# A rebuilt opening in a time-warping alignment kernel: x normalised by halves, squares summed in PSUM, first loads on two queues

## The chip, the cores and the metric

The kernel is one program on one core of a Trainium2 chip. A core has a matrix engine (TensorE, PE in the rows), a vector engine (VectorE, DVE), a scalar engine (ScalarE, ACT), GpSimd (POOL) and a sync engine (SyncE, SP); each runs its own instruction list in order, and they meet through semaphores. Transfers are issued by SP and ACT here, each on a queue of its own, and carried by 16 DMA engines. The metric is device microseconds of one execution, as a median of runs.

## What is computed

x and the context are both 4 batches of 256 rows of 128 numbers. x is normalised row by row, and every context row is compared with every row of the normalised x of its batch (Euclidean distance, D of 256 by 256). A dynamic-programming sweep turns D into the cost R of the cheapest monotone path, a backtrack follows that path, context rows are added up along it, and the result goes through a gate into x. A mixture-of-experts block follows. The reference, cut to the part that the change touches:

```python
def _layernorm(x, axis=-1, eps=1e-05):
    m = jnp.mean(x, axis=axis, keepdims=True)
    v = jnp.var(x, axis=axis, keepdims=True)
    return (x - m) / jnp.sqrt(v + eps)
...
    def _pairwise_euclidean(a, b):
        aa = jnp.sum(a * a, axis=-1)[:, None]
        bb = jnp.sum(b * b, axis=-1)[None, :]
        ab = a @ b.T
        return jnp.sqrt(jnp.maximum(aa + bb - 2.0 * ab, 0.0))
...
    def _align_one(small, large):
        T_small, d = small.shape
        T_large = large.shape[0]
        D = _pairwise_euclidean(small, large)
        R = _dtw_cost(D)
        i_idx, j_idx, valid = _backtrack(R, T_small, T_large)
        contrib = small[i_idx] * valid[:, None].astype(small.dtype)
        expanded = jnp.zeros((T_large, d), dtype=small.dtype).at[j_idx].add(contrib)
        return expanded
...
x = x + jnp.tanh(g_xattn[0]) * _L0_xattn_ref(ctx_1024, _layernorm(x, axis=-1))
```

## The kernel before

The order on each engine is the order in which the code is written; nothing reorders it. The 1024 tokens of x lie as 8 tiles of 128 partitions by 128 columns: tile n holds half h = n // 4 of the rows of batch b = n % 4. The opening has these steps, by the lines of the kernel before:

1. SP loads x in one transfer (L315), then the constants c32 (L316; an identity matrix for turning tiles is in them) and the gates; ACT loads ctxT, the context turned to 128 partitions by 1024 columns (L400). PE runs 14 warm-up products meanwhile (L868), POOL and DVE fill buffers.
2. DVE takes mean and variance of the 8 tiles (`moments`, L549, L553, L557), ACT the root (L405), DVE the reciprocal (L562) and the 8 tiles xn (`normed`, L564).
3. PE turns 4 tiles of xn into bank 0 (L877), sums the squares of the context over the partitions by two products with a matrix of ones into banks 6 and 7 (L880), turns the other 4 tiles into bank 1 (L891), and forms 8 products of xnT with ctxT, the dots, in banks 2 to 5 (`dots`, L886). ACT squares ctxT (L407), sums the squares of each token (`token_squares`, L414, with a read of the accumulator after each), copies the turned tiles to xnT (L419) and the summed squares to ctxsum (L422).
4. DVE makes each of the 8 tiles of squared distances in two instructions: minus twice the dot plus ctxsum (L581), then plus the token's own sum bb, and not below zero (L588). ACT takes the roots (L426), SP stores each pair of tiles to dist_dram (L322).
5. When all four stores have landed, SP loads the distances back into Dk, in a skewed layout in which every lane of the sweep has its column (L330): four loads of the first 64 steps (lanes_in_first), one for each batch, then four of the rest.
6. ACT copies the first steps of Dk to Dring (L432), and DVE begins the sweep: 286 steps, each a scan (L603), a minimum (L611), a shuffle (L616) and a row of masks (L623).

From step 6 on nothing is touched by the change: sweep, backtrack through masks, alignment, experts, output. The weights are loaded on SP's queue behind step 5 and used far later.

Of the kernel before, what the change touches and what calls it, by code (L numbers as in the profile page):

```python
# [23 lines left out]
P = 128  # L24
# [76 lines left out]
def build(nc, x_tok, ctx_t, ctx_blk, gates, w_gate, w_up, w_down, w_router, w_a1, b_a1, w_a2, b_a2,  # L101
# [4 lines left out]
    with ExitStack() as stack:  # L106
# [3 lines left out]
        def sem(name):  # L110
            return stack.enter_context(nc.semaphore(name))
# [52 lines left out]
        ctxsum = sb("ctxsum", [P, BATCH * ROWS])  # L164
        sq_junk = sb("sq_junk", [P, DIM])
# [54 lines left out]
        x_in, ctx_in, c32_in, c16_in, ctxb_in = map(sem, ("x_in", "ctx_in", "c32_in", "c16_in", "ctxb_in"))  # L220
# [5 lines left out]
        bb_ready, xnT_psum, xnT_ready, ctxsq_ready = map(sem, ("bb_ready", "xnT_psum", "xnT_ready", "ctxsq_ready"))  # L226
        ctxsum_psum, ctxsum_ready, act_step = map(sem, ("ctxsum_psum", "ctxsum_ready", "act_step"))
        warm_clear, crossed = sem("warm_clear"), sem("crossed")
# [85 lines left out]
        def _(sp):  # L314
            sp.dma_start(x[:], x_tok).then_inc(x_in, 16)  # L315
# [12 lines left out]
            for part in range(2):  # L328
                for b in (0, 2, 1, 3):
                    sp.dma_start(*lanes_load(part, b)).then_inc(lanes_in[part], 16)  # L330
# [68 lines left out]
        def _(sc):  # L399
# [4 lines left out]
            sc.wait_ge(var_ready, 1)  # L404
            nc.scalar.activation(std[:], var[:], ACT.Sqrt).then_inc(std_ready, 1)  # L405
            sc.wait_ge(ctx_in, 16)
            nc.scalar.activation(ctxsq[:], ctxT[:], ACT.Square).then_inc(ctxsq_ready, 1)  # L407

            def token_squares(h):
                for n in range(h * BATCH, (h + 1) * BATCH):  # L410
                    sc.wait_ge(xn_ready, n + 1)
                    if n:
                        sc.wait_ge(bb_ready, n)
                    nc.scalar.activation(sq_junk[:], xn[:, n, :], ACT.Square, accum_out=bb[:, n:n + 1]).then_inc(bb_ready, 1)  # L414

            token_squares(0)
            for h in range(HALVES):
                sc.wait_ge(xnT_psum, BATCH * (h + 1))
                nc.scalar.activation(xnT[:, h * 512:(h + 1) * 512], bank[h][:], ACT.Copy).then_inc(xnT_ready, 1)  # L419
            for h in range(2):  # L420
                sc.wait_ge(ctxsum_psum, h + 1)
                nc.scalar.activation(ctxsum[:, h * 512:(h + 1) * 512], bank[6 + h][:], ACT.Copy).then_inc(ctxsum_ready, 1)  # L422
            token_squares(1)
# [10 lines left out]

            sc.wait_ge(lanes_in[0], 16 * BATCH)
# [101 lines left out]
        def _(dve):  # L537
# [8 lines left out]
            def moments(src, tiles, var_sem):  # L546
# [4 lines left out]
                dve.wait_ge(dve_step, steps[0])  # L551
                for n in tiles:
                    nc.vector.bn_aggr(mv[:, n, :], stats[:, n, :]).then_inc(dve_step, 1)  # L553
# [3 lines left out]
                nc.vector.tensor_scalar(var[:, own], mv[:, own, 1], 1e-5, None, ALU.add).then_inc(var_sem, 1)  # L557

# [11 lines left out]
            dve.wait_ge(x_in, 16)  # L570
            moments(x, range(TILES), var_ready)
            dve.wait_ge(std_ready, 1)
            normed(x, range(TILES), xn_ready)

            dve.wait_ge(ring_clear, 2)
            for n in range(TILES + 1):
                if n < TILES:
                    b = n % BATCH
                    dve.wait_ge(dot_psum, n // 2 * 2 + 2)
                    dve.wait_ge(ctxsum_ready, b // 2 + 1)  # L580
                    nc.vector.scalar_tensor_tensor(  # L581
                        out=DT[:, n, SKEW:SKEW + ROWS], in0=bank[2 + n // 2][:, (n % 2) * ROWS:(n % 2 + 1) * ROWS], scalar=-2.0,
                        in1=ctxsum[:, b * ROWS:(b + 1) * ROWS], op0=ALU.mult, op1=ALU.add).then_inc(crossed, 1)
                if n:
                    tile = DT[:, n - 1, SKEW:SKEW + ROWS]
                    dve.wait_ge(crossed, n)
                    dve.wait_ge(bb_ready, n)
                    nc.vector.tensor_scalar(tile, tile, bb[:, n - 1:n], 0.0, ALU.add, ALU.max).then_inc(sqdist_ready, 1)  # L588

# [132 lines left out]
            tiles0, tiles1 = range(BATCH), range(BATCH, TILES)  # L722
# [139 lines left out]
        def _(pe):  # L862
# [12 lines left out]
            for n in range(BATCH):  # L875
                pe.wait_ge(xn_ready, n + 1)
                nc.tensor.transpose(bank[0][:, n * P:(n + 1) * P], xn[:, n, :], ident).then_inc(xnT_psum, 1)  # L877
            pe.wait_ge(ctxsq_ready, 1)
            for h in range(2):
                mm(bank[6 + h][:], ones[:], ctxsq[:, h * 512:(h + 1) * 512], start=True, stop=True).then_inc(ctxsum_psum, 1)  # L880

            def dots(h):
                pe.wait_ge(xnT_ready, h + 1)
                for b in range(BATCH):
                    n = h * BATCH + b
                    mm(bank[2 + n // 2][:, (n % 2) * ROWS:(n % 2 + 1) * ROWS], xnT[:, n * P:(n + 1) * P],  # L886
                       ctxT[:, b * ROWS:(b + 1) * ROWS], start=True, stop=True).then_inc(dot_psum, 1)

            for n in range(BATCH, TILES):
                pe.wait_ge(xn_ready, n + 1)  # L890
# [237 lines left out]
```

## Time and profile before

| | us |
|---|---|
| median of three runs | 367.74 |
| lowest and highest of them | 365.59, 368.38 |
| the profiled execution | 366.2 |
| its span, first to last instruction | 363.9 |
| first scan of the sweep starts, within the span | 28.24 |

The profile shows one execution; its rows give starts and durations in microseconds from the span's start. What of the 366.2 us lies outside the span (2.3 us) has no rows. In the busy shares of a whole run the opening is hardly seen, since it is 28 us of 364: it is read from the timeline of each engine and from the chain, which follows the last instruction back to what released it at every step.

### The profile page before, as it was taken

The page shows a single profiled execution, that of the slowest core. Times are in us where ns is not written, and L with a number is a line of the kernel's source. Part 1 is how long each engine was busy: PE and PEld are TensorE (multiplying, and loading weights), DVE is VectorE, ACT ScalarE, POOL GpSimd, SP SyncE. Part 2 cuts the span into 40 slices and gives each one's busy share as a digit, 9 for nine tenths or more (in the row PEclk, how much of TensorE's full clock was granted, in tenths as well). Part 3 has the DMA queues.
Part 4 walks back from the last instruction along what each step waited for, and adds up shares of the span by engine and source line. Part 5 has one row for each costly group of instructions (what it writes and reads, how often), then busy time and mean ns, then how long its engine had stood idle before and what let it go on. Part 6 is the DMA issues. An engine that isn't in the chain of part 4 may idle for free.

```text
span 363.9 us, 3955 instructions
## 1 busy us (share of the span) xinstructions
PE 173.6 (48%) x725; PEld 114.3 (31%) x725; DVE 295.8 (81%) x1774; ACT 122.3 (34%) x233; POOL 32.4 (9%) x29
## 2 busy tenths in 40 slices
PE   5800000000000000000646159999899999999985
PEld 1600000000000000000234016467566776777763
DVE  6518999999999999999979888849667667667773
ACT  2711232222111210000432000385556555555551
POOL 5000000000000000000000000116412111011220
PEclk9855555555555555555675559998999999999996
DMA  3059900000320000301210000000000000000000
GB/s 136 0 175 306 342 18 0 1 1 0 59 44 1 0 1 6 72 10 23 28 9 0 6 0 0 2 0 1 0 2 1 0 2 0 30 2 0 1 2 29
DMA packets 23956, 11.91 MB, mean 33 GB/s; under 512 B 18732, under 2 KB 23052, under 8 KB 23820
## 3 DMA queue, kind: packets, MB, share of 16 engines
q1 hardware_dynamic: 23788, 11.14, 11.8%
q10 hardware_dynamic: 144, 0.52, 0.4%
q14 instruction: 18, 0.15, 0.1%
q8 instruction: 6, 0.10, 0.1%
HBM read 8.60 MB, written 3.01 MB: 32 GB/s over the span
## 4 chain that ended last, share of the span: by engine, by line
DVE 53%; PE 35%; ACT 4%; issue 4%; DMA 3%; SPq 1%; DVEq 0%; ACTq 0%
DVE ring L603 18%; DVE K L623 12%; DVE ring L616 11%; PE bank L964 9%; PE bank L966 8%; PE bank L965 8%; DVE junk L679 4%; PE bank L868 3%; PE bank L1044 2%; DVE lab L661 1%; DMA x<-x_tok 1%; PE bank L947 1%; DVE act L798 1%; PE bank L948 1%; DMA dist_dram<-DT 1%
## 5 line engine op out<-in xcount | busy, mean ns | idle before, releaser
L868 PE MATMUL bank<-warm_in,warm_w 128*128 128x512 f16 x69 | 21.3, 472 | 171.1 <-DVE K L623 158.4
L623 DVE TENSOR_TENSOR K<-ring 128x32 f16<-128x32 f32 x286 | 79.5, 279 | 0.0
L603 DVE TENSOR_TENSOR_SCAN ring<-ring,Dring 128x16 f32<-128x16 f32 x285 | 71.6, 251 | 1.3
L868 PEld LDWEIGHTS bank<-warm_in,warm_w 128*128 128x128 f16 x69 | 7.6, 116 | 182.5 <-issue 165.4
L798 DVE TENSOR_TENSOR act<-silu,bank 112x512 f32<-112x512 f32 x48 | 32.7, 687 | 33.1 <-ACT silu L501 33.0
L432 ACT ACTIVATE Dring<-Dk 128x128 f32<-128x128 f32 (+1 forms) x36 | 14.3, 414 | 111.8 <-DVE ring L603 103.9
L611 DVE TENSOR_TENSOR ring<-ring 128x16 f32<-128x16 f32 x285 | 50.2, 176 | 0.0
L501 ACT ACTIVATE silu<-bank 112x512 f32<-112x512 f32 x48 | 28.6, 597 | 44.0 <-PE bank L966 44.0
L616 DVE STREAM_SHUFFLE ring<-ring 128x1 f32<-128x1 f32 x285 | 43.1, 151 | 0.0
L964 PE MATMUL bank<-xT_hi,gu_hi 128*112 128x512 f32 x96 | 40.1, 418 | 0.0
L966 PE MATMUL bank<-xT_hi,gu_lo 128*112 128x512 f32 x96 | 38.2, 398 | 0.0
L965 PE MATMUL bank<-xT_lo,gu_hi 128*112 128x512 f32 x96 | 38.0, 396 | 0.0
L805 DVE TENSOR_TENSOR act_lo<-act,act_hi 112x512 fp32r<-112x512 f32 x40 | 32.1, 804 | 0.2 <-ACT act_hi L507 0.2
L507 ACT ACTIVATE act_hi<-act 112x512 fp32r<-112x512 f32 x48 | 29.9, 624 | 3.5 <-DVE act L798 3.5
L375 POOL TENSOR_TENSOR acc<-acc,scaled 128x512 f32<-128x512 f32 x12 | 15.4, 1285 | 75.6 <-DVE scaled L817 75.6
L365 POOL MEMSET actor<- 32x1024 f32 x1 | 0.9, 942 | 225.1 <-DVE x L711 225.1
L964 PE MATMUL bank<-act_hi,dn_hi 112*128 112x512 f32 x48 | 19.9, 415 | 1.4 <-ACT act_hi L507 1.4
L965 PE MATMUL bank<-act_lo,dn_hi 112*128 112x512 f32 x48 | 19.5, 406 | 0.0
L966 PE MATMUL bank<-act_hi,dn_lo 112*128 112x512 f32 x48 | 19.5, 406 | 0.0
L964 PEld LDWEIGHTS bank<-xT_hi,gu_hi 128*112 128x112 f32 x96 | 16.9, 176 | 8.3 <-issue 3.9
L966 PEld LDWEIGHTS bank<-xT_hi,gu_lo 128*112 128x112 f32 x96 | 17.0, 177 | 5.6
L965 PEld LDWEIGHTS bank<-xT_lo,gu_hi 128*112 128x112 f32 x96 | 17.1, 178 | 4.5
(143 smaller groups left out, 290.8 us busy)
## 6 DMA issues: line engine op xcount, KB each, us to landing
gu_w<-w_gate SPq DMA_DIRECT2D x1, 1344.0 KB, 8.9
gu_w<-w_up SPq DMA_DIRECT2D x1, 1344.0 KB, 12.4
dn_w<-w_down SPq DMA_DIRECT2D x1, 1344.0 KB, 16.5
dist_dram<-DT SPq DMA_DIRECT2D x4, 320.0 KB, 2.9
Dk<-dist_dram SPq DMA_DIRECT2D x4, 222.0 KB, 4.2
KT<-mask_dram SPq DMA_DIRECT2D x8, 96.0 KB, 2.7
ctxT<-ctx_t ACTq DMA_DIRECT2D x1, 512.0 KB, 4.9
x<-x_tok SPq DMA_DIRECT2D x1, 512.0 KB, 4.7
```

What stands on the lines that cost most here:

```text
L501: nc.scalar.activation(silu[:, v % 2, :], bank[v % 2][0:SUB, :], ACT.Silu).then_inc(silu_ready, 1)
L507: nc.scalar.activation(act_hi[:, v % (2 * SUBS), :], act[:, v % 2, :], ACT.Copy).then_inc(act_hi_ready, 1)
L603: nc.vector.tensor_tensor_scan(out=row[:, HALO + 1:ROW], data0=row[:, 0:LANE_COLS], data1=Dring[:, t % (D_SLOTS * GROUP), :], initial=row[ ...
L611: nc.vector.tensor_tensor(out=ring[:, t % RING, 0:LANE_COLS], in0=before[:, HALO:ROW - 1], in1=before[:, HALO + 1:ROW], op=ALU.min).then_i ...
L616: nc.vector.stream_shuffle(out=ring[:, (t + LAG) % RING, HALO:HALO + 1], in_=ring[:, t % RING, ROW - 1:ROW], mask=halo_from).then_inc(swee ...
L623: nc.vector.tensor_tensor(out=dst, in0=windows(t, HALO, 1), in1=windows(t, 0, HALO), op=ALU.is_ge)\
L798: nc.vector.tensor_tensor(out=act[:, v % 2, :], in0=silu[:, v % 2, :], in1=bank[2 + v % 2][0:SUB, :], op=ALU.mult).then_inc(act_ready, 1)
L805: nc.vector.tensor_tensor(**low_operands(v)).then_inc(act_lo_ready, 1)
L868: last = mm(bank[at][:], warm_w[:], warm_in[:], start=True, stop=True)
L964: mm(dst, w_hi, a_hi, start=start, stop=False)
L965: mm(dst, w_hi, a_lo, start=False, stop=False)
L966: return mm(dst, w_lo, a_hi, start=False, stop=stop)
```

## The change

- x is loaded by two transfers on SP's queue, one for each half of 4 tiles, each with a semaphore of its own. Variance, root, reciprocal and xn are done for 4 tiles at a time; on DVE the sums of the second half's tiles stand ahead of the first half's reciprocal, and its variance behind the first half's xn.
- The product with the matrix of ones now writes into banks 2 to 5, where the dots follow without clearing (start=False), so that PSUM holds their sum. xnT is copied with a scale of -2. Since banks 2 to 5 take both halves, the squares are summed twice: four products of 512 columns where there were two.
- A token's squares are not summed: bb is 128 (1 - 1e-5 rstd^2), from the variance, in two small DVE instructions for all 8 tiles. ACT loses `token_squares` and the copies to ctxsum; ctxT is squared in two pieces of 512 columns, ahead of the roots.
- DVE makes a tile of squared distances in one instruction, from PSUM.
- Of the four first loads into Dk, SP issues those of batches 0 and 1, and ACT those of 2 and 3, behind a wait of its own for the stores. The loads of the rest stay on SP, behind its two.

```diff
--- before.py
+++ after.py
-            sp.dma_start(x[:], x_tok).then_inc(x_in, 16)
+            for h in range(HALVES):
+                own = slice(h * BATCH, (h + 1) * BATCH)
+                sp.dma_start(x[:, own, :], x_tok[:, own, :]).then_inc(x_in[h], 16)
...
-            for part in range(2):
-                for b in (0, 2, 1, 3):
-                    sp.dma_start(*lanes_load(part, b)).then_inc(lanes_in[part], 16)
+            for b in range(BATCH // 2):
+                sp.dma_start(*lanes_load(0, b)).then_inc(lanes_in[0], 16)
+            for b in (0, 2, 1, 3):
+                sp.dma_start(*lanes_load(1, b)).then_inc(lanes_in[1], 16)
...
-            sc.wait_ge(var_ready, 1)
-            nc.scalar.activation(std[:], var[:], ACT.Sqrt).then_inc(std_ready, 1)
             sc.wait_ge(ctx_in, 16)
-            nc.scalar.activation(ctxsq[:], ctxT[:], ACT.Square).then_inc(ctxsq_ready, 1)
-
-            def token_squares(h):
-                for n in range(h * BATCH, (h + 1) * BATCH):
-                    sc.wait_ge(xn_ready, n + 1)
-                    if n:
-                        sc.wait_ge(bb_ready, n)
-                    nc.scalar.activation(sq_junk[:], xn[:, n, :], ACT.Square, accum_out=bb[:, n:n + 1]).then_inc(bb_ready, 1)
-
-            token_squares(0)
+            for j in range(2):
+                cols = slice(j * 512, (j + 1) * 512)
+                nc.scalar.activation(ctxsq[:, cols], ctxT[:, cols], ACT.Square).then_inc(ctxsq_ready, 1)
+            for h in range(HALVES):
+                own = slice(h * BATCH, (h + 1) * BATCH)
+                sc.wait_ge(var_ready, h + 1)
+                nc.scalar.activation(std[:, own], var[:, own], ACT.Sqrt).then_inc(std_ready, 1)
             for h in range(HALVES):
                 sc.wait_ge(xnT_psum, BATCH * (h + 1))
-                nc.scalar.activation(xnT[:, h * 512:(h + 1) * 512], bank[h][:], ACT.Copy).then_inc(xnT_ready, 1)
-            for h in range(2):
-                sc.wait_ge(ctxsum_psum, h + 1)
-                nc.scalar.activation(ctxsum[:, h * 512:(h + 1) * 512], bank[6 + h][:], ACT.Copy).then_inc(ctxsum_ready, 1)
-            token_squares(1)
+                nc.scalar.activation(xnT[:, h * 512:(h + 1) * 512], bank[h][:], ACT.Copy, scale=-2.0).then_inc(xnT_ready, 1)
...
+            for h in range(HALVES):
+                sc.wait_ge(dist_stored[h], 16 * BATCH // 2)
+            sc.wait_ge(cleared, 2)
+            for b in range(BATCH // 2, BATCH):
+                sc.dma_start(*lanes_load(0, b)).then_inc(lanes_in[0], 16)
...
-            def moments(src, tiles, var_sem):
+            def sums(src, tiles):
 
                 for n in tiles:
                     nc.vector.bn_stats(stats[:, n, :], src[:, n, :]).then_inc(dve_step, 1)
                 steps[0] += len(tiles)
                 dve.wait_ge(dve_step, steps[0])
+
+            def aggregate(tiles, var_sem):
...
-            dve.wait_ge(x_in, 16)
-            moments(x, range(TILES), var_ready)
+            tiles0, tiles1 = range(BATCH), range(BATCH, TILES)
+            dve.wait_ge(x_in[0], 16)
+            moments(x, tiles0, var_ready)
+            dve.wait_ge(x_in[1], 16)
+            sums(x, tiles1)
             dve.wait_ge(std_ready, 1)
-            normed(x, range(TILES), xn_ready)
+            normed(x, tiles0, xn_ready)
+            aggregate(tiles1, var_ready)
+            dve.wait_ge(std_ready, 2)
+            normed(x, tiles1, xn_ready)
+            link(nc.vector.tensor_tensor(out=bb[:], in0=rstd[:], in1=rstd[:], op=ALU.mult))
+            link(nc.vector.tensor_scalar(bb[:], bb[:], -1e-5 * DIM, float(DIM), ALU.mult, ALU.add))
 
             dve.wait_ge(ring_clear, 2)
-            for n in range(TILES + 1):
-                if n < TILES:
-                    b = n % BATCH
-                    dve.wait_ge(dot_psum, n // 2 * 2 + 2)
-                    dve.wait_ge(ctxsum_ready, b // 2 + 1)
-                    nc.vector.scalar_tensor_tensor(
-                        out=DT[:, n, SKEW:SKEW + ROWS], in0=bank[2 + n // 2][:, (n % 2) * ROWS:(n % 2 + 1) * ROWS], scalar=-2.0,
-                        in1=ctxsum[:, b * ROWS:(b + 1) * ROWS], op0=ALU.mult, op1=ALU.add).then_inc(crossed, 1)
-                if n:
-                    tile = DT[:, n - 1, SKEW:SKEW + ROWS]
-                    dve.wait_ge(crossed, n)
-                    dve.wait_ge(bb_ready, n)
-                    nc.vector.tensor_scalar(tile, tile, bb[:, n - 1:n], 0.0, ALU.add, ALU.max).then_inc(sqdist_ready, 1)
-
+            for n in range(TILES):
+                dve.wait_ge(dot_psum, n // 2 * 2 + 2)
+                nc.vector.tensor_scalar(DT[:, n, SKEW:SKEW + ROWS], bank[2 + n // 2][:, (n % 2) * ROWS:(n % 2 + 1) * ROWS],
+                                        bb[:, n:n + 1], 0.0, ALU.add, ALU.max).then_inc(sqdist_ready, 1)
...
-            for n in range(BATCH):
-                pe.wait_ge(xn_ready, n + 1)
-                nc.tensor.transpose(bank[0][:, n * P:(n + 1) * P], xn[:, n, :], ident).then_inc(xnT_psum, 1)
-            pe.wait_ge(ctxsq_ready, 1)
-            for h in range(2):
-                mm(bank[6 + h][:], ones[:], ctxsq[:, h * 512:(h + 1) * 512], start=True, stop=True).then_inc(ctxsum_psum, 1)
+            def context_squares(h):
+
+                for j in range(2):
+                    pe.wait_ge(ctxsq_ready, j + 1)
+                    mm(bank[2 + 2 * h + j][:], ones[:], ctxsq[:, j * 512:(j + 1) * 512], start=True, stop=False)
+
+            def turn_normed(h):
+
+                for b in range(BATCH):
+                    n = h * BATCH + b
+                    pe.wait_ge(xn_ready, n + 1)
+                    nc.tensor.transpose(bank[h][:, b * P:(b + 1) * P], xn[:, n, :], ident).then_inc(xnT_psum, 1)
 
             def dots(h):
+
                 pe.wait_ge(xnT_ready, h + 1)
                 for b in range(BATCH):
                     n = h * BATCH + b
                     mm(bank[2 + n // 2][:, (n % 2) * ROWS:(n % 2 + 1) * ROWS], xnT[:, n * P:(n + 1) * P],
-                       ctxT[:, b * ROWS:(b + 1) * ROWS], start=True, stop=True).then_inc(dot_psum, 1)
-
-            for n in range(BATCH, TILES):
-                pe.wait_ge(xn_ready, n + 1)
-                nc.tensor.transpose(bank[1][:, (n - BATCH) * P:(n - BATCH + 1) * P], xn[:, n, :], ident).then_inc(xnT_psum, 1)
+                       ctxT[:, b * ROWS:(b + 1) * ROWS], start=False, stop=b % 2 == 1).then_inc(dot_psum, 1)
+
+            for h in range(HALVES):
+                context_squares(h)
+                turn_normed(h)
             for h in range(HALVES):
                 dots(h)
             pe.wait_ge(gates_in, 16)
```

PE before, between the 14 warm-up products and the dots (ctxsq: squares of the context; c with xn: turning a tile):

```order
L868 MATMUL bank<-warm_in,warm_w 128x512 x13
L877 MATMUL bank<-c,xn 128x128 [waits xn_ready,c32_in,cleared]
L877 MATMUL bank<-c,xn 128x128 [waits xn_ready] x3
L880 MATMUL bank<-ctxsq,ones 128x512 [waits ctxsq_ready]
L880 MATMUL bank<-ctxsq,ones 128x512
L891 MATMUL bank<-c,xn 128x128 [waits xn_ready] x4
L886 MATMUL bank<-ctxT,xnT 128x256 [waits xnT_ready]
L886 MATMUL bank<-ctxT,xnT 128x256 x3
L886 MATMUL bank<-ctxT,xnT 128x256 [waits xnT_ready]
```

PE with the change, the same stretch:

```order
L871 MATMUL bank<-warm_in,warm_w 128x512 x13
L882 MATMUL bank<-ctxsq,ones 128x512 [waits ctxsq_ready,c32_in,cleared]
L882 MATMUL bank<-ctxsq,ones 128x512 [waits ctxsq_ready]
L889 MATMUL bank<-c,xn 128x128 [waits xn_ready] x4
L882 MATMUL bank<-ctxsq,ones 128x512 [waits ctxsq_ready] x2
L889 MATMUL bank<-c,xn 128x128 [waits xn_ready] x4
L896 MATMUL bank<-ctxT,xnT 128x256 [waits xnT_ready]
L896 MATMUL bank<-ctxT,xnT 128x256 x3
L896 MATMUL bank<-ctxT,xnT 128x256 [waits xnT_ready]
```

The squares' products have moved ahead of the turned tiles, wait for the constants in their stead, and come once for each half.

ACT before, from the load of ctxT to the first copy of Dring (lanes_in_first: the four first loads of Dk):

```order
L400 DMA ctxT<-ctx_t 128x1024
L402 ACT_TABLE_LOAD
L402 ACTIVATE std<-ones 128x8 [waits cleared]
L405 ACTIVATE std<-var 128x8 [waits var_ready,act_step]
L407 ACTIVATE ctxsq<-ctxT 128x1024 [waits ctx_in]
L414 ACTIVATE sq_junk,bb<-xn 128x128 [waits xn_ready]
L414 ACTIVATE sq_junk,bb<-xn 128x128 [waits bb_ready,xn_ready] x3
L419 ACTIVATE xnT<-bank 128x512 [waits xnT_psum] x2
L422 ACTIVATE ctxsum<-bank 128x512 [waits ctxsum_psum] x2
L414 ACTIVATE sq_junk,bb<-xn 128x128 [waits bb_ready,xn_ready] x4
L426 ACTIVATE DT<-DT 128x256 [waits sqdist_ready] x8
L432 ACTIVATE Dring<-Dk 128x16x8 [waits lanes_in_first]
```

ACT with the change, the same stretch:

```order
L402 DMA ctxT<-ctx_t 128x1024
L404 ACT_TABLE_LOAD
L404 ACTIVATE std<-ones 128x8 [waits cleared]
L409 ACTIVATE ctxsq<-ctxT 128x512 [waits ctx_in,act_step]
L409 ACTIVATE ctxsq<-ctxT 128x512
L413 ACTIVATE std<-var 128x4 [waits var_ready] x2
L416 ACTIVATE xnT<-bank 128x512 [waits xnT_psum] x2
L419 ACTIVATE DT<-DT 128x256 [waits sqdist_ready] x8
L432 DMA Dk<-dist_dram 16x16x64 [waits cleared,dist_stored_1,dist_stored_0]
L432 DMA Dk<-dist_dram 16x16x64
L425 ACTIVATE Dring<-Dk 128x16x8 [waits lanes_in_first]
```

The squares of the context have moved ahead of the roots of the variance, eight squares of tokens and two copies are gone, and two loads stand between the roots of the distances and the first copy.

## Rows read from the trace of the kernel before

**Rows 1.** The chain that ended last, 0 to 32 us: start us, us, what.
```profile
0.74 4.73 DMA x<-x_tok
...
5.49 1.66 DVE stats L549 x8
...
10.25 2.69 PE bank L880 x4
12.94 0.45 PE bank L891 x4
...
20.01 2.96 DMA dist_dram<-DT
...
23.80 0.60 SPq L330
...
25.09 2.67 DMA Dk<-dist_dram
...
28.24 0.26 DVE ring L603
```

**Rows 2.** Timeline of PE, 0 to 32 us: start, busy, line, tile, count [idle before].
```profile
1.46 5.05 PE L868 MATMUL bank<-warm_in,warm_w 128*128 128x512 f16 x14 [1.46 <-POOL warm_w L361]
9.10 1.15 PE L877 MATMUL bank<-c,xn 128*128 128x128 f32 x4 [2.58 <-DVE xn L564]
10.04 2.90 PE L880 MATMUL bank<-ctxsq,ones 128*128 128x512 f32 x4
...
13.21 3.62 PE L886 MATMUL bank<-ctxT,xnT 128*128 128x256 f32 x16
```

**Rows 3.** Stretches of 1 us: busy of PE, PEld, DVE, ACT, POOL, PEclk, DMA share, GB/s.
```profile
8.00:9.00 1.00, 0.00 (x0) 0.00 (x0) 0.62 (x4) 0.88 (x2) 0.00 (x0) 0.83 0.00 0
9.00:10.00 1.00, 0.91 (x4) 0.77 (x5) 1.00 (x5) 0.91 (x5) 0.00 (x0) 0.50 0.00 0
...
12.00:13.00 1.00, 1.00 (x5) 0.45 (x5) 0.00 (x0) 0.00 (x0) 0.00 (x0) 0.96 0.00 0
...
25.00:26.00 1.00, 0.00 (x0) 0.00 (x0) 0.00 (x0) 0.00 (x0) 0.00 (x0) 0.50 0.46 88
```

**Rows 4.** Timeline of DVE, 0 to 32 us.
```profile
7.17 0.64 DVE L553 BATCH_NORM_AGGREGATE mv<-stats 128x2 f32<-128x6 f32 x8
7.85 0.17 DVE L557 TENSOR_SCALAR var<-mv 128x8 f32<-128x8 f32 x1
...
8.60 2.14 DVE L564 TENSOR_SCALAR xn<-x,mv,rstd 128x128 f32<-128x128 f32 x8
14.64 0.76 DVE L581 SCALAR_TENSOR_TENSOR DT<-bank,ctxsum 128x256 f32<-128x256 f32 x2 [3.90 <-ACT ctxsum L422]
...
18.88 0.61 DVE L588 TENSOR_SCALAR DT<-DT,bb 128x256 f32<-128x256 f32 x2
```

**Rows 5.** Timeline of ACT, 0 to 32 us (ACTq: its DMA issues).
```profile
0.73 0.40 ACTq L400 DMA_DIRECT2D ctxT<-ctx_t  x1
...
8.23 1.04 ACT L407 ACTIVATE ctxsq<-ctxT 128x1024 f32<-128x1024 f32 x1
9.18 0.29 ACT L414 ACTIVATE sq_junk<-xn 128x128 f32<-128x128 f32 x1
...
19.26 0.72 ACT L426 ACTIVATE DT<-DT 128x256 f32<-128x256 f32 x2 [0.18 <-DVE DT L588]
```

**Rows 6.** Timeline of SP's issues, 0 to 32 us.
```profile
0.74 0.38 SPq L315 DMA_DIRECT2D x<-x_tok  x1
1.19 0.42 SPq L316 DMA_DIRECT2D c<-const  x1
...
17.39 2.98 SPq L322 DMA_DIRECT2D dist_dram<-DT  x4
```

**Rows 7.** DMA issues by tile: count, KB each, median us from issue to landing.
```profile
ctxT<-ctx_t ACTq DMA_DIRECT2D x1, 512.0 KB, 4.9
...
c<-const SPq DMA_DIRECT2D x1, 186.5 KB, 4.9
```

More of the change, by code:

```diff
@@ L163, in build @@
         ctxsq = sb("ctxsq", [P, BATCH * ROWS])
-        ctxsum = sb("ctxsum", [P, BATCH * ROWS])
-        sq_junk = sb("sq_junk", [P, DIM])
         xnT = sb("xnT", [P, TILES * P])
@@ L218, in build @@
         bank = [stack.enter_context(nc.psum_tensor(f"bank{i}", [P, 512], F32)) for i in range(8)]
-        x_in, ctx_in, c32_in, c16_in, ctxb_in = map(sem, ("x_in", "ctx_in", "c32_in", "c16_in", "ctxb_in"))
+        ctx_in, c32_in, c16_in, ctxb_in = map(sem, ("ctx_in", "c32_in", "c16_in", "ctxb_in"))
+        x_in = [sem(f"x_in_{h}") for h in range(HALVES)]
         gates_in, weights_in, router_in = map(sem, ("gates_in", "weights_in", "router_in"))
@@ L225, in build @@
         var_ready, std_ready, xn_ready = map(sem, ("var_ready", "std_ready", "xn_ready"))
-        bb_ready, xnT_psum, xnT_ready, ctxsq_ready = map(sem, ("bb_ready", "xnT_psum", "xnT_ready", "ctxsq_ready"))
-        ctxsum_psum, ctxsum_ready, act_step = map(sem, ("ctxsum_psum", "ctxsum_ready", "act_step"))
-        warm_clear, crossed = sem("warm_clear"), sem("crossed")
+        xnT_psum, xnT_ready, ctxsq_ready = map(sem, ("xnT_psum", "xnT_ready", "ctxsq_ready"))
+        act_step = sem("act_step")
+        warm_clear = sem("warm_clear")
         warm = sem("warm")
@@ L557, in moments @@
                 nc.vector.tensor_scalar(var[:, own], mv[:, own, 1], 1e-5, None, ALU.add).then_inc(var_sem, 1)
+            def moments(src, tiles, var_sem):
+                sums(src, tiles)
+                aggregate(tiles, var_sem)
             def normed(src, tiles, out_sem):
@@ L719, in low_tokens @@
                     .then_inc(xT_lo_ready, 1)
-            tiles0, tiles1 = range(BATCH), range(BATCH, TILES)
             residual(0)
```

## The prediction

> **What bounds the kernel now.** I read the chain that ended last first, in order of time, because the change touches only what lies ahead of the sweep and the sweep is one long DVE stage. The reader is to see in it that no other engine carries the start: the load of x, statistics, sums of squares, turned tiles, the last store, the first loads of Dk and the first scan follow each other without slack [rows 1]. The first scan starts at 28.24 us, so each microsecond that the opening loses moves everything behind it. Nothing behind it waits for a load that the shift could uncover: the loads of later steps and of the weights are issued on SP behind the first loads and move with them.
>
> Then I read each engine's timeline over those 28 us. PE ends its warm-ups at 6.51 (1.46 + 5.05) and has nothing until 9.10, where xn comes; the two squares' products then take 2.90 [rows 2]. The stretches tell why so long: the granted clock is at 2.4 GHz until within the stretch 8 to 9 (mean 0.83), at 1.2 from 9 to 10 (0.50), and up again in the stretch 12 to 13 (0.96) [rows 3]. It fell after PE had been idle since 6.51, and rose after PE had worked from 9.10 on. DVE stands still for 3.90 us before its first tile of distances, waiting for ACT's ctxsum [rows 4]; from there to the last root DVE is the pace, with two instructions a tile [rows 4, 5].
>
> **The change part by part.**
>
> *When PE can begin.* The squares' products need ctxT and c32, not x. ctxT lands at 0.73 + 4.9 = 5.6 [rows 5, 7]; ACT squares the first half in half of 1.04, so to 6.2 [rows 5]. c32 lands at 1.19 + 4.9 = 6.1 now, and stands behind one more issue on SP, 1.19 - 0.74 = 0.45, so 6.1 to 6.55 [rows 6, 7]. The warm-ups last to 6.51: PE goes on at 6.5 without a hole, and I take the clock to stay at 2.4 GHz for the whole stretch, since what it did before it fell, two idle microseconds, is no longer there.
>
> *PE's list.* At 2.4 GHz 16 records of 256 columns (8 dots) took 3.62, 0.226 each [rows 2]; a record of 512 columns is then 0.45, and two squares' products (4 records) 1.8. Four turned tiles took 0.45 at that level [rows 1]. The list is squares 1.8, turn 0.45, squares 1.8, turn 0.45, dots 3.62: 8.1 us. The second pair of squares, which is new, costs 1.8 of it. From 6.5, with 0.1 for joints, the dots end at 14.7.
>
> *Does xn come in time?* The first half of x lands at 5.47 at the latest, where all of x lands now [rows 1], and not before 3.4, since a load of 64 KB took 2.67 from issue [rows 1]; I take 4.5, the middle. Four tiles of statistics are half of 1.66, the variances half of 0.64 and 0.17 [rows 1, 4]: variance at 5.9. ACT's root is queued behind the two squares of ctxT, to 5.6 + 1.04 = 6.7; there the new order costs, and x's half has 0.8 us to spare. From the variance's start to xn's start are 0.75 now (7.85 to 8.60), 0.56 without the variance [rows 4]: xn begins at 7.3, and four tiles at 2.14 / 8 = 0.27 are done at 8.4. PE arrives at 8.3. For the second half DVE adds half of 0.64 and 0.75, to 9.5, and four tiles more, to 10.6; PE arrives at 10.6. The two sides meet within 0.2 us. If x's first half lands only at 5.47, the second half's sums, which stand ahead of the reciprocal on DVE, delay it too: 5.5 + 0.83 + 0.5 + 0.83 + 0.2 puts xn at 7.9 in place of 7.3. So halving x is worth 0 against that case of 0.6 late. The copies to xnT, 0.6 each, lie beside the second squares and the first dots. The two instructions for bb, 0.2 each as the variance's 0.17, end near 11.0, before the first pair of dots (about 12): no cost.
>
> *Tail to the last store.* After the last pair of dots DVE makes two tiles; the form from SBUF took 0.61 for two, the one from PSUM with a second input 0.76 [rows 4]; I take 0.7 since the source is PSUM. The last root ended 0.5 after DVE's last tile (19.49 to 19.98) [rows 4, 5]. 14.7 + 0.7 + 0.5 = 15.9, against 20.01 [rows 1]: **4.1 us earlier**. What goes with it: the eight squares of tokens and their reads on ACT, the two copies to ctxsum for which DVE waited, and eight instructions of DVE.
>
> *Stores.* Pairs now follow PE's dots, 3.62 / 4 = 0.9 us apart; before, four issues lay within 2.98 [rows 6], nearly the same pace, so the last store is taken to land 2.96 after its issue as before [rows 1]. If they bunch up, the cost is some tenths.
>
> *First loads.* SP issues four, and the last two are 23.80 and 25.09 for the second and the fourth [rows 1]. With two each on SP and ACT the last goes out **1.29 us earlier**, if ACT issues at SP's pace, as it did at the start (0.40 against 0.38) [rows 5, 6]. The transfers have room: the engines were busy 0.46 while SP issued them [rows 3]. ACT waits for the stores, with only the copies to Dring queued behind that wait, which need the loads anyway. Bounds: 0, if the two queues take turns, and 1.29. I take 1.29, since the rows with both queues at work are the nearest. SP's loads of the rest run ahead by as much and share the engines with ACT's two; today's did so too with SP's last.
>
> *Sum.* 4.1 + 1.3 = 5.4. The profiled execution of 366.2 goes to 360.8 and its span from 363.9 to 358.5. It lies 1.5 below the median of the three runs, 367.74; the median of all four is (366.2 + 367.74) / 2 = 367.0. From there: **361.6 us**.
>
> **Rivals.**
>
> *The loads don't go out faster.* The two queues' loads are 256 short runs of 256 bytes each, and if whatever makes their descriptors serves one queue at a time, the fourth lands where it did. For it: each issue takes 0.60 [rows 1], more than the 0.38 to 0.42 of loads with 128 longer runs [rows 5, 6], so the cost goes with the runs. Against it: the starts of x and ctxT lay side by side at no visible cost. It gives 367.0 - 4.1 = 362.9. The Trainium skill speaks for this rival: "DMA: Bandwidth & Descriptors", section "Queues, rings and completion order", says that SP and ACT own rings on the same 16 engines and no descriptor generator of their own, and its section "Issuing engines are not separate DMA queues" allows a saving of the sequencer's issue time alone. By the second sentence 1.29 stands, by the first it may be 0; no row shows short runs on both queues.
>
> *The clock falls all the same.* A mean of 0.83 over the stretch 8 to 9 puts the fall at about 8.7, and 0.96 over 12 to 13 the rise at about 12.1 [rows 3]. If it is low for the same 3.4 us, 1.7 us of PE's work is lost. It gives 361.6 + 1.7 = 363.3. For it: PE waits for xn at 8.3 and 10.6, close to the fall. Against it: these holes are tenths, not 2.6 us.
>
> *The doubled squares on a slow PE: slower than before.* The change puts 1.8 us more on PE and makes PE the pace of the opening. If the clock falls at 8.7 and stays at 1.2 GHz, the 6.0 us that are left (8.7 to 14.7) take 12.0, and the gain of 5.4 turns into a loss of 0.6: 367.6; with the loads unhelped, 368.9. It decides from 10.8 us at the low level (half of it is 5.4). Against it: in the trace of before the clock rose under the same kinds of products.
>
> **How the numbers follow.** A change of 1% (3.7 us) is about what runs of this kernel can tell from none: they spread from 365.59 to 368.38. Forecast 0.80; loads unhelped 0.08; clock falls for a while 0.07; slow PE 0.05. The forecast's own range is 360.0 to 363.0 (0.6 for x's half and some tenths of stores and joints on the high side; 0.3 on the low side if c32 and ctxT land early; the rest is the spread of a median of runs). The range takes in the two middle rivals: 359.8 to 364.0. Chances: the forecast and most of the two middle rivals are faster by over 1%, 0.87; what is left of them and the slow PE's 367.6 are within 1%, 0.11; 0.02 for slower by more.
>
> **What would show it.** In the profile after: PE without a hole of a microsecond from 1.5 to 14.7 and a granted clock of 1.00 throughout; the first squares' record at about 6.5; the last store issued at about 15.9; two loads of Dk from ACT and two from SP side by side, the last landing 3.4 after the stores are in; the first scan at about 22.9, and the same 335.7 us behind it. Wrong it would be if squares or dots take twice their price, if DVE's first tile waits for bb or xn, if the four loads land one after another, or if the sweep's steps or a later stage take longer than they did.

## The result, and the profile after

| | before | changed |
|---|---|---|
| median of six runs, us | 366.96 | 361.91 |
| lowest and highest | 364.19, 368.68 | 359.57, 363.10 |
| profiled execution, us | 366.2 | 363.07 |
| its span | 363.9 | 360.8 |
| first scan of the sweep in it | 28.24 | 22.81 |

The ratio is 0.986, with a 95% interval of 0.983 to 0.990: 5.05 us less by the medians. In the profile the first scan comes 5.43 us earlier, the end of the span only 3.1. So two questions are open behind the number: which terms made up the 5.43 us, and where 2.3 us were given back.

The chain of the changed kernel, 0 to 32 us, which answers [rows 1]:

```profile
1.46 5.17 PE bank L871 x14
6.63 1.74 PE bank L882 x4
8.37 0.50 PE bank L889 x4
8.87 1.72 PE bank L882 x4
10.58 0.44 PE bank L889 x4
11.02 0.88 PE bank L896 x4
...
12.03 2.98 DVE DT L592 x7
...
15.03 0.82 ACT DT L419 x2
...
15.87 2.27 DMA dist_dram<-DT
...
18.21 0.71 SPq L330
...
18.97 3.37 DMA Dk<-dist_dram
...
22.36 0.42 ACT Dring L425
...
22.81 0.26 DVE ring L607
```

PE now carries the start, without a hole from the warm-ups to the dots, and the squares (L882), turns (L889) and dots (L896) have the prices that were forecast. The last store goes out at 15.87, where 15.9 was predicted. Behind that point the sum of the terms is right and the terms are not. The store lands 2.27 after its issue, and not 2.96. The last first load that the chain goes through is now SP's second (issued 18.97), and it takes 3.37 to land and not 2.67. From the landing of the stores to the first scan were 5.27 us (22.97 to 28.24), and are 4.67 (18.14 to 22.81): the second queue brought 0.60 and not 1.29. So 4.14 + 0.69 + 0.60 = 5.43, against 4.1 + 0 + 1.3.

PE, DVE, ACT and SP in their timelines, against [rows 2] and [rows 4 to 6]:

```profile
6.46 1.91 PE L882 MATMUL bank<-ctxsq,ones 128*128 128x512 f32 x4
...
10.42 0.60 PE L889 MATMUL bank<-c,xn 128*128 128x128 f32 x4
10.86 3.62 PE L896 MATMUL bank<-ctxT,xnT 128*128 128x256 f32 x16
```

```profile
4.85 0.87 DVE L547 BATCH_NORM_STATS2 stats<-x 128x6 f32<-128x128 f32 x4 [0.98 <-DMA x<-x_tok]
...
6.25 0.87 DVE L547 BATCH_NORM_STATS2 stats<-x 128x6 f32<-128x128 f32 x4
7.15 0.18 DVE L568 RECIPROCAL rstd<-std 128x4 f32<-128x4 f32 x1
...
9.46 1.11 DVE L570 TENSOR_SCALAR xn<-x,mv,rstd 128x128 f32<-128x128 f32 x4
...
12.03 3.36 DVE L592 TENSOR_SCALAR DT<-bank,bb 128x256 f32<-128x256 f32 x8 [1.17 <-PE bank L896]
```

```profile
6.38 0.21 ACT L413 ACTIVATE std<-var 128x4 f32<-128x4 f32 x1
...
18.20 1.34 ACTq L432 DMA_DIRECT2D Dk<-dist_dram  x2
```

```profile
18.21 1.60 SPq L330 DMA_DIRECT2D Dk<-dist_dram  x2
19.85 2.57 SPq L332 DMA_DIRECT2D Dk<-dist_dram  x4
```

The reader is to see that xn of the second half begins at 9.46 and its last tile is done at 10.57, while PE comes to its turn at 10.42, and that SP's two issues now take 1.60 together. The first of them takes 0.71, as it did in the kernel before, where SP issued alone; the second takes 0.84, where it took 0.60 [rows 1]. The line of before for that first issue:

```profile
23.04 0.71 SPq L330
```

What was given back lies far behind the change. The sweep ends 5.45 us earlier, and the first turn of the masks starts 4.65 earlier (187.13 before, 182.48 after): the last two groups of masks took 0.8 longer in all on their way through DRAM in this execution. Then the nine warm-ups that stand on PE between the product of the block entries and the first product of the path (`warm_up(9, 3)`) took twice as long. First PE before, then PE changed:

```profile
213.03 3.59 PE L868 MATMUL bank<-warm_in,warm_w 128*128 128x512 f16 x8 [11.18 <-DVE junk L679]
217.16 0.40 PE L937 MATMUL bank<-entry,c 4*128 4x32 f32 x2 [0.54 <-DVE junk L679]
217.49 2.12 PE L868 MATMUL bank<-warm_in,warm_w 128*128 128x512 f16 x9
```

```profile
208.37 3.60 PE L871 MATMUL bank<-warm_in,warm_w 128*128 128x512 f16 x8 [11.17 <-DVE junk L683]
212.50 0.63 PE L947 MATMUL bank<-entry,c 4*128 4x32 f32 x2 [0.54 <-DVE junk L683]
213.06 4.02 PE L871 MATMUL bank<-warm_in,warm_w 128*128 128x512 f16 x9
```

The same work stands there in both; the eight warm-ups before it brought PE to 2.4 GHz in the one execution and not in the other. The granted clock was 1.00 in the stretch 217 to 218 before, and still 0.50 in the stretch 216 to 217 in the changed kernel. Of the 1.9 us that this cost, 1.45 were left where the path's products ended (227.46 before, 224.26 after: 3.20 earlier).

### The profile page after: what moved, and what is told of

Its sections match the earlier page's. It is cut to its first block, busy times and chain, and to the rows that moved or that the text cites. A ratio compares the mean times of both kernels' runs of the same rounds, so it can differ in the third digit from the quotient of the medians.

```text
span 360.8 us, 3924 instructions
## 1 busy us (share of the span) xinstructions
PE 172.6 (48%) x729; PEld 114.7 (32%) x729; DVE 294.9 (82%) x1770; ACT 119.2 (33%) x217; POOL 32.5 (9%) x29
## 4 chain that ended last, share of the span: by engine, by line
DVE 52%; PE 41%; issue 3%; DMA 2%; ACT 1%; SPq 0%; POOL 0%; DVEq 0%; POOLq 0%
DVE ring L607 18%; DVE K L627 12%; DVE ring L620 11%; PE bank L974 10%; PE bank L976 9%; PE bank L975 9%; PE bank L871 4%; DVE junk L683 4%; PE bank L1054 2%; DVE lab L665 1%; PE bank L957 1%; PE bank L958 1%; PE bank L882 1%; DMA Dk<-dist_dram 1%; DVE DT L592 1%
## 5 line engine op out<-in xcount | busy, mean ns | idle before, releaser
L871 PE MATMUL bank<-warm_in,warm_w 128*128 128x512 f16 x69 | 22.8, 498 | 168.0 <-DVE K L627 155.3
```

The costliest lines, as they stand in the source:

```text
L871: last = mm(bank[at][:], warm_w[:], warm_in[:], start=True, stop=True)
```

## The experiments

Each reading is one profile of each kernel, taken at the first scan and at the steps before it. These repeat to two tenths where the clock did the same: the last store was issued between 15.85 and 16.06 in the six kernels that leave the opening as it is, or change it without effect, and in which the clock rose early. Only the last two kernels were timed for a ratio.

**1. Loads on one queue again.** The split is undone, everything else stays.

```diff
-            for b in range(BATCH // 2):
-                sp.dma_start(*lanes_load(0, b)).then_inc(lanes_in[0], 16)
-            for b in (0, 2, 1, 3):
-                sp.dma_start(*lanes_load(1, b)).then_inc(lanes_in[1], 16)
+            for part in range(2):
+                for b in (0, 2, 1, 3):
+                    sp.dma_start(*lanes_load(part, b)).then_inc(lanes_in[part], 16)
...
```

> The changed kernel, but SP issues all four first loads of Dk again, in the order of before. The reading is the time from the landing of the last store (SP's first load issue) to the first scan, 4.6 us in the changed kernel and 5.2 in the kernel before. Theory (issue time is what the second queue saves): the fourth issue goes out 1.3 us later, and lands 2.7 after it, so 5.2 us and a first scan at 23.4. Rival (descriptors of both queues come one after another, and the store's faster landing is the rest): 4.6 us and a first scan at 22.8.

From the stores' landing to the first scan were 5.40 us, 0.73 more than the 4.67 with two queues; the theory said 0.6. (The 4.67 is one draw of a term that scatters, as experiments 7 to 9 show; against its mean of 4.94 over nine profiles the difference is 0.46.) The first scan itself started at 24.39 and not at 23.4, and the rest of that is another thing: PE's clock rose late, so that the 14 warm-ups lasted 6.10 us and held the squares up until 7.40. PE's timeline in this kernel:

```profile
1.46 6.10 PE L865 MATMUL bank<-warm_in,warm_w 128*128 128x512 f16 x14 [1.46 <-POOL warm_w L362]
7.40 1.88 PE L876 MATMUL bank<-ctxsq,ones 128*128 128x512 f32 x4
```

Ten profiles have the changed kernel's opening warm-ups; in three of them the squares began at 7.4, in the others between 6.42 and 6.69. The trace's first entry of the granted clock at 1.00 stands at 7.38 to 7.47 in those three, and at 4.74 to 5.74 in the others.

**2. x in one transfer.**

```diff
-            for h in range(HALVES):
-                own = slice(h * BATCH, (h + 1) * BATCH)
-                sp.dma_start(x[:, own, :], x_tok[:, own, :]).then_inc(x_in[h], 16)
+            sp.dma_start(x[:], x_tok).then_inc(x_in[0], 16)
...
```

> The changed kernel, but x comes in one transfer, and both halves' sums wait for it. Theory (the sides of xn and of PE's list meet, so that xn late by some tenths is all lost): x lands near 5.5, the first reciprocal moves from 7.15 to 7.8, and the first scan by 0.5, to 23.3. Rival 1 (PE alone is the pace and xn has slack): 22.8. Rival 2 (landing by halves is what moved the start): over 1 us, 23.8 or more.

The squares began at 6.54, PE then waited for xn (the first turn took 1.00 in the chain in place of 0.50), and the first tile of distances came at 12.66 against 12.03: 0.63 for the halves, which is the theory's case (it said 0.5). The first scan at 23.96 adds 0.5 that came later, in the loads: 5.19 us from the stores' landing with the same code that took 4.67. That term scatters, which experiments 7 to 9 take up.

**3. Squares summed once.** The second half's dots start without the context's squares.

```diff
...
             for h in range(HALVES):
-                context_squares(h)
+                if h == 0:
+                    context_squares(h)
                 turn_normed(h)
```

> The changed kernel without the second pair of squares' products: the distances of the second half lack the context's squares, so the output is another one, and the time only tells what the pair costs. Theory (xn of the second half is ready only near 10.5, where PE now arrives): PE waits there, and the first scan comes at most 0.2 us earlier, at 22.6 or later. Rival (PE's list is the only pace): the pair's 1.7 us come off, and the first scan starts at 21.1.

The first tile of distances came at 12.01 against 12.03, the last store went out at 15.85 against 15.87. Two products fewer on PE bring 0.02 us; PE waits in their place for xn:

```profile
8.24 0.66 PE L889 MATMUL bank<-c,xn 128*128 128x128 f32 x4
9.90 1.10 PE L889 MATMUL bank<-c,xn 128*128 128x128 f32 x4 [1.00 <-DVE xn L570]
10.84 3.62 PE L896 MATMUL bank<-ctxT,xnT 128*128 128x256 f32 x16
```

The first scan at 23.34 is later by the loads alone (5.22 us). So the doubled squares cost next to nothing here, and the second half's xn is as much the bound as PE's list.

**4. A short warm-up.** `warm_up(14)` ahead of the squares becomes `warm_up(4)`.

> The changed kernel with 4 warm-up products in place of 14 ahead of the squares, so that PE is idle from about 3.2 to 6.4 and its clock is at the low level when the squares begin. Theory (the clock kept at 2.4 GHz is a part of the gain): the squares' first pair takes 3.4 us in place of 1.7, the clock rises after about 3 us of work, and the first scan starts 1.5 to 1.8 us later, at 24.3 to 24.6. Rival (the wait for xn hides a slow PE): below 0.5 us, at 23.3 or earlier.

PE's timeline:

```profile
1.46 1.89 PE L871 MATMUL bank<-warm_in,warm_w 128*128 128x512 f16 x4 [1.46 <-POOL warm_w L363]
6.64 3.75 PE L882 MATMUL bank<-ctxsq,ones 128*128 128x512 f32 x4 [3.29 <-ACT ctxsq L409]
10.19 0.78 PE L889 MATMUL bank<-c,xn 128*128 128x128 f32 x4
10.81 1.88 PE L882 MATMUL bank<-ctxsq,ones 128*128 128x512 f32 x4
```

The first pair of squares at the low level took 3.75 against 1.91, the second 1.88 again; the first tile of distances came at 14.13, 2.1 later, and the first scan at 25.00. The trace's first entry of the granted clock at 1.00 stands at 10.55 here, against 5.48 in the changed kernel. The theory stands, the price is 0.3 to 0.6 higher than expected. Of the 2.1, 0.18 is the later start of the squares, which waited for ACT (6.64 against 6.46), so the clock kept up is worth some 1.9 us of the opening.

**5. Two instructions a tile.**

```diff
+                    nc.vector.tensor_scalar(DT[:, n, SKEW:SKEW + ROWS], bank[2 + n // 2][:, (n % 2) * ROWS:(n % 2 + 1) * ROWS],
+                                            bb[:, n:n + 1], None, ALU.add).then_inc(crossed, 1)
...
+                    nc.vector.tensor_scalar(tile, tile, 0.0, None, ALU.max).then_inc(sqdist_ready, 1)
```

> The changed kernel, but each tile of distances is made in two DVE instructions again (add bb from PSUM, then the maximum with zero in SBUF). Theory (one instruction a tile is worth what DVE then needs beyond PE's pace): eight tiles at 0.65 to 0.7 us in place of 0.42, so the last is ready 1.6 to 2.2 us later, and the first scan starts at 24.4 to 25.0. Rival (the stores' pace or ACT's roots hide it): below 0.5 us, at 23.3 or earlier.

The last store went out at 17.73, 1.86 later: a tile every 0.59 us in place of 0.42. Of the 1.86, 0.28 is PE's later list in this run (dots from 11.14 and not 10.86), which leaves 1.58 for the second instruction, at the low end of the theory. But the store took 3.05 us to land, near the 2.96 of the kernel before, and the first scan came at 25.25, a little past the range. Every kernel with one instruction a tile had 2.26 or 2.27, but for the one of experiment 6. In the trace of before the reason can be seen to some extent. Its stretches around the end of the stores:

```profile
21.25:21.50 0.25, 0.00 (x0) 0.00 (x0) 0.00 (x0) 0.00 (x0) 0.00 (x0) 0.50 1.09 404
...
21.75:22.00 0.25, 0.00 (x0) 0.00 (x0) 0.00 (x0) 0.00 (x0) 0.00 (x0) 0.50 0.21 67
22.00:22.25 0.25, 0.00 (x0) 0.00 (x0) 0.00 (x0) 0.00 (x0) 0.00 (x0) 0.50 0.07 26
22.25:22.50 0.25, 0.00 (x0) 0.00 (x0) 0.00 (x0) 0.00 (x0) 0.00 (x0) 0.50 0.07 26
```

All 16 DMA engines are full until about 21.8, and then one is left alone (a mean of 0.07 is about a sixteenth) for some 0.7 us. While the stores moved, the queue of the kind "instruction" moved one packet in the kernel before (between 20 and 21 us), and so it did in experiments 5 and 7; in every kernel with 2.26 or 2.27 it moved only after the store had landed. That is what the next one tests.

**6. Eight fills on DVE.** One instruction a tile, and eight tiny fills where DVE waits for the dots.

```diff
+            for n in range(TILES):
+                nc.vector.memset(tile1[5][:, n:n + 1], 0.0).then_inc(dve_step, 1)
+            steps[0] += TILES
+            dve.wait_ge(dve_step, steps[0])
             dve.wait_ge(ring_clear, 2)
```

> The changed kernel with eight fills of one unused column on DVE, between bb and the first tile of distances, where DVE waits 1.2 us for the dots. DVE then has issued as many instructions by the stores as with two instructions a tile, but makes the tiles at the changed kernel's pace. Theory (the last store lands after 3.0 us and not 2.3 where the instruction queue moves a packet beside the stores, and that packet comes at a place in DVE's instruction list): the packet stands beside the stores again, the last store lands 2.9 to 3.1 us after its issue, and the first scan starts 0.7 us later than it would. Rival (stores that come faster land faster): 2.3, and no packet there.

DMA queues of this kernel from 15 to 21 us, and its chain:

```profile
q1 hardware_dynamic: 895, 1.06, 48.4%
q14 instruction: 1, 0.01, 1.1%
```

```profile
12.07 2.99 DVE DT L596 x7
...
15.07 0.82 ACT DT L419 x2
...
15.91 3.43 DMA dist_dram<-DT
```

The pace of the tiles and the issue of the last store (15.91) are the changed kernel's, the packet is back beside the stores, and the store lands 3.43 after its issue: 1.16 later, more than the 0.7 expected. The first scan came at 24.44. The rival, that faster stores land faster, falls. The packet's own time goes the same way as the lateness: it took 0.31 us in the kernel before, 0.31 in experiment 5, 0.69 in 7 and 1.03 here, and the stores landed after 2.96, 3.05, 3.18 and 3.43.

**7. The split alone, in the kernel before.** The same edit as the change's, nothing else.

> The kernel before with nothing but the first loads of Dk split over SP and ACT. From the last store's landing to the first scan were 5.2 us. Theory (the second queue saves two issues, less what the loads of the rest take away by running into them): 4.5 to 4.6 us, and a first scan at 27.6. Prediction's own term: 1.3 us less, 3.9 us, a first scan at 26.9. Rival (no saving): 28.2.

From the stores' landing to the first scan 5.14 against 5.27: 0.13 saved. The prediction's 1.29 falls, and even the theory's 0.6 to 0.7 was not there in this profile.

**8. The rest behind the first loads.**

```diff
+            sp.wait_ge(lanes_in[0], 16 * BATCH)
             for b in (0, 2, 1, 3):
                 sp.dma_start(*lanes_load(1, b)).then_inc(lanes_in[1], 16)
```

> The changed kernel, but SP issues the four loads of the rest only when the four first loads have landed. Theory (the first loads of SP land 3.4 us after issue, in place of 2.7, because the loads of the rest share the engines with them): the last lands 0.6 us earlier, and the first scan starts at 22.2. Rival (the two queues' descriptors hold each other up): 22.8 as now. Later loads go out some 2.5 us later; the sweep needs the rest at step 64, so nothing waits there.

From the landing to the scan 4.47 us, with SP's second load in 3.17. That is 0.20 less than the changed kernel's 4.67, and 0.47 less than 4.94, the mean of nine profiles in the table below; the theory said 0.6. SP's second load doesn't get back to the 2.67 of one queue, so the rival is true for a part of the loss. (The squares began at 7.41 here, so the first scan stands at 23.47.)

**9. One queue, and the rest behind.** Both edits of 1 and 8.

> The changed kernel with all four first loads on SP, and the loads of the rest behind their landing. From the last store's landing to the first scan: 5.40 with one queue, 4.47 with two queues and the rest behind. Theory (the loads of the rest cost the last first load 0.1 to 0.2 on one queue, since they start behind it): 5.2 to 5.3, so that the second queue alone is worth 0.8. Rival (the rest costs as much on one queue as on two, 0.4): 5.0, and the second queue is worth 0.5.

5.36: above the theory's range by 0.06. On one queue the loads of the rest cost nothing that can be seen (5.40 with them).

The four cases together, in us from the stores' landing to the first scan:

| first loads | rest straight behind | rest after the landing |
|---|---|---|
| on one queue | 5.27, 5.40 | 5.36 |
| on two queues | 4.47 to 5.22, mean 4.94 (nine profiles) | 4.47, 4.40 |

The second queue alone is worth 0.9 (5.34 to 4.43), and 0.5 of that is lost on the average where SP goes on to the rest at once. The right column has two profiles, and one of the nine beside it (experiment 5) lost nothing; why the nine scatter isn't shown.

**10. A longer warm-up in the chain of entries.**

```diff
-            pe.wait_ge(entries_ready, BLOCKS - 9)
-            warm_up(8, 3)
+            pe.wait_ge(entries_ready, 8)
+            warm_up(15, 3)
```

> The changed kernel, but the warm-ups beside the chain of entries begin after 8 entries and not after 23, and are 15 and not 8. The first scan is untouched at 22.8. Theory (the profiled run of the changed kernel gave 1.5 us back because the clock rose only at 217, after nine slow warm-ups that stand between the entry product and the products of the path): the clock is up before the entry product, these nine take 2.0 us in place of 4.0, and from the entry product to the first path product lie 2.5 us in place of 4.6. Rival (the changed opening itself causes the late rise): the nine take 4.0 again.

The first scan came at 23.05, and the nine took 3.99. The edit was mis-sized: an entry takes 0.53 us (31 of them from 200.6 to 217.1 in the trace of before), so the 15 warm-ups, which lasted from 200.37 to 205.1, ended 7.2 us before the entry product, and PE had gone back to the low level (0.50 granted in the stretch 211 to 212). This run told nothing about the cause. What tells is the count over all profiles with the old warm-ups there: the nine took 2.12 in six (before, 2, 3, 5, 6, 8) and 3.7 to 4.0 in six (changed, a repeat of it, 1, 4, 7, 9). Among the slow ones is 7, with the opening of the kernel before, and five of the fast ones have the changed opening. So the changed opening isn't the cause.

**11 and 12. The combined kernel, and the changed kernel again.** Combined: the rest behind the first loads, `warm_up(11)` in the opening, and 24 warm-ups from the 15th entry on.

> The changed kernel with three edits: the loads of the rest behind the first loads' landing; 11 warm-ups in the opening and not 14, so that they end before the squares even where the clock rises late; 24 warm-ups from the 15th entry on and not 8 from the 23rd, so that PE works up to the entry product. Theory: first scan at 22.3 to 22.6 whenever the clock rises; the nine warm-ups behind the entry product take 2.0 us. The time is 1 to 2.5 us below the changed kernel's, near 360.2, and it spreads less. Rival (the clock's rise is drawn anew in each run whatever stands there): the nine take 4.0 in some runs, and the time is within 0.5 us of the changed kernel's.

> The changed kernel itself, beside the combined one on the same chip. Expected again 361.9 with a spread of 3 us; in the profile the opening's 14 warm-ups take 5.0 to 6.1 us, the last store lands 2.27 after its issue, and the nine warm-ups behind the entry product take either 2.1 or 4.0.

PE of the combined kernel, in the opening and at the entry product:

```profile
1.46 4.59 PE L872 MATMUL bank<-warm_in,warm_w 128*128 128x512 f16 x11 [1.46 <-POOL warm_w L364]
6.52 1.96 PE L883 MATMUL bank<-ctxsq,ones 128*128 128x512 f32 x4 [0.47 <-ACT ctxsq L410]
...
204.06 6.80 PE L872 MATMUL bank<-warm_in,warm_w 128*128 128x512 f16 x24 [7.04 <-DVE junk L684]
212.32 0.40 PE L948 MATMUL bank<-entry,c 4*128 4x32 f32 x2 [1.47 <-DVE junk L684]
212.66 2.12 PE L872 MATMUL bank<-warm_in,warm_w 128*128 128x512 f16 x9
```

First scan at 22.61, the nine in 2.12. Its six runs lie between 359.71 and 361.42 with a median of 360.18, where 360.2 was expected, and a ratio of 0.982 (0.978 to 0.986) to the kernel before. The changed kernel beside it had 362.33 (360.49 to 364.87), ratio 0.986 (0.981 to 0.991); in its profile the late rise came twice, with the squares at 7.41 and the nine in 4.02, and the first scan at 24.08. The two ratios have overlapping intervals, and no interval was taken for the 2.15 us between the two kernels themselves; of the 36 pairs of one run of each, the combined kernel is the faster in 34. The gain is thus likely, its size is not settled, and which of the three edits brought it was not separated. That the clock was up at the entry product rests on one profile and on the narrower spread, 1.7 us against 4.4.

## Why the prediction was right, step by step

- **When PE begins** (6.5): 6.46. The prediction took it for certain; it is a draw, since the warm-ups themselves end near 7.5 where the clock rises late (three of ten profiles), and that costs 0.9. The profile of after drew well here.
- **PE's list** (8.1 us, dots to 14.7): from 6.46 to 14.48. The clock stayed up for all of it, and experiment 4 prices what it would have been without: some 1.9 us. The rival of the falling clock didn't come true, and its price of 1.7 was near.
- **xn meets PE's list within 0.2**: right, and shown from both sides. Halves undone cost 0.63 (0.6 was the bound), the second squares left out bring 0.02. The 1.8 us that the prediction counted for these squares are no cost at all beside xn. The first half's xn came at 7.37, where 7.3 was predicted, but by another path. The prediction had it wait for ACT's root, with 0.8 us to spare for x. The root was done at 6.59; DVE itself was the pace, with the second half's sums until 7.12 ahead of the reciprocal, and x had nothing to spare.
- **Tail** (0.7 and 0.5 behind the dots): last tile at 15.39, last root at 15.85, so 0.91 and 0.46. The 0.2 more is about what PE's list ended early. With the one instruction a tile undone the last store came 1.58 later (experiment 5, without PE's 0.28). Sum to the last store 4.14, predicted 4.1.
- **Stores** (2.96 kept): wrong by 0.69. The step failed because the landing was taken for a property of the stores' pace. Experiment 6 shows that it hangs on where DVE's instruction list has got to: with as many instructions as two a tile need, the instruction queue's packet meets the stores, and one DMA engine finishes late. That the packet delays that engine is argued, from the traces of four kernels; that eight instructions bring both back is shown.
- **First loads** (1.29): the wrong term. It measured 0.60 in the profile, 0.13 in the kernel before, and 0.40 between the means of the table (5.34 and 4.94). Two things ate it. One is that the queues hold each other up: SP's second load landed 3.17 after its issue and not 2.67, with nothing behind it, and 0.24 of this 0.50 is the issue itself (0.84 beside ACT's and 0.60 alone; the first issue took 0.71 either way). The other is the loads of the rest, which now run against the first loads. The last landing came 4.20 after the stores were in, not 3.4. The bound of 0 to 1.29 was right, the value taken in it was not. The nearest row was the one with long runs on both queues, and it did not carry over to short ones. By the Trainium skill, "DMA: Bandwidth & Descriptors", section "Issuing engines are not separate DMA queues", the time on the sequencer to start a transfer is all that a second queue saves; the traces agree for 0.9 of 1.29, and only with nothing behind it on SP. By its section "Queues, rings and completion order", SP and ACT have no descriptor generator of their own. The strict reading of that, no gain, is refuted by the 0.9; that SP's second issue grows from 0.60 to 0.84 speaks for a part of it.

The two errors, 0.69 missed and 0.69 too much, cancel, and that is luck: the 4.1 to the last store was understood, the 1.3 behind it was met by two wrong terms. Of the median, 361.6 was predicted and 361.91 came. It lies so near in part by luck too, since each kernel's six runs spread over 3.5 to 4.5 us.

- **The rest of the span**: taken as unchanged, 335.7 us behind the first scan. It was 338.0 (360.8 less 22.81), so this sign of the prediction was not met. Its work is unchanged; by the clock's draw at the entry product and the masks' way through DRAM one execution differs from the next by some 2 us, and the profile of after happened to draw badly.

## What to carry to other kernels

Where a stage is a race of two chains, price both: leaving out the work on one (here 1.7 us of products) shows whether it costs anything. Here a second DMA queue saved 0.9 us with nothing issued right behind the first loads, and 0.4 on the average with more loads behind them, so what isn't urgent is better put behind a wait for their landing. And when the sum of a prediction is met, check its terms: two that were off by 0.7 us each hid in a total that was right to 0.1.

## What the runs showed of the hardware that was not expected

- Eight more instructions on an engine, in time that it had to wait anyway, moved a packet of the instruction queue beside a store and made it land 1.16 us later (3.43 against 2.27), with one DMA engine busy alone at the end (a mean share of 0.07 from 18.25 to 18.75). What is counted before such a packet comes was not looked for.
- The granted clock in the rows reads 1.00 from the start of the span in every run, also where PE plainly ran at half of that: in experiment 4 the squares' records took 0.94 each between 6.6 and 10.4 (3.75 for four) and 0.47 after (1.88), with 1.00 granted throughout.

```profile
7.00:8.00 1.00, 1.00 (x2) 0.45 (x2) 0.93 (x6) 0.00 (x0) 0.00 (x0) 1.00 0.00 0
8.00:9.00 1.00, 1.00 (x2) 0.34 (x1) 1.00 (x7) 0.00 (x0) 0.00 (x0) 1.00 0.00 0
9.00:10.00 1.00, 1.00 (x2) 0.23 (x1) 0.66 (x5) 0.20 (x1) 0.00 (x0) 1.00 0.00 0
```

The trace has no entry of the granted clock before the first one at 1.00, which stands at 10.55 in this run and at 5.25 in the kernel before, and the column reads 1.00 where there is no entry. Up to that point the level is to be read from the time of a record. The prediction's reading, at 2.4 GHz until the fall, was wrong for the first nine of the 14 warm-ups: in the trace of before they start 0.43 us apart until 5.27, and 0.21 to 0.22 apart after it.
